# Moving projection 0's second part ahead of tile 7's scaling, and loading the first attention unit in two halves, in a one-core transformer layer

### What is the reference?

```python
# first half: a spectral mixer
q, kv = fft(x_n @ W_q.T), fft(x_n @ W_kv.T)        # by head, each scaled to length 1; x_n = layernorm(x)
x = x + ifft(q * cumsum(kv)).real @ W_o.T
# second half: h0 = layernorm(x)
xa = rmsnorm(h0, ln1_w)
q, k, v = xa @ Wq.T, xa @ Wk.T, xa @ Wv.T          # 16 heads of 16, causal softmax(q k / 4) v
attn = attention(q, k, v) @ Wo.T
mod = 0.1 * tanh(attn @ A)
h = rmsnorm(h0, ln2_w)
gate = silu(h @ W_in.T + mod * (h @ A) @ B)
return x + h0 + (gate * (h @ W_up.T)) @ W_down.T
```

### Which lines change?

It has two parts.

1. `rest_of(0)` (DVE) and `second_part(0)` (ACT) are taken out of their place behind tile 7's scaling and put ahead of it: on DVE in turn 8 between `multiply(6)` and `unit(7)`, on ACT in turn 8 behind `scale_u(4)` and ahead of `first_part(1)`.
2. `load_stacks(0)` issues four DMAs of 192 KB in place of two of 384 KB: q and k of heads 0 and 1 on the new semaphore `first_heads`, then q and k of heads 2 and 3 on `stacked[0]`. Use 0 waits for the first two, use 8 for the others.

For units 1 to 7 the condition `n == (0 if u else G // 2 * QT)` is n == 0, as before: they wait for both of their DMAs ahead of their first product.

```diff
-SPLIT_TURNS = {NT: (0, 1), NT + 1: (2,), NT + 2: (3,)}
+SPLIT_TURNS = {NT: (1,), NT + 1: (2,), NT + 2: (3,)}
@@ load_stacks(unit), SP
+                if unit == 0:
+                    for heads, landed in ((slice(0, G // 2), first_heads), (slice(G // 2, G), stacked[0])):
+                        cols = slice(heads.start * BANK, heads.stop * BANK)
+                        for w, place in enumerate((q_stack[0:KROWS, c, g, heads, :], k_stack[0:KROWS, g, c, heads, :])):
+                            sp.dma_start(place.rearrange("p h n -> p (h n)"),
+                                         spread[w, c, :, g, :, cols].rearrange("s d n -> d s n")).then_inc(landed, 16)
+                    return
@@ use_ring(use), PE
-                if n == 0:
+                if u == 0 and n == 0:
+                    pe.wait_ge(first_heads, 16 * STACK_LOADS)
+                if n == (0 if u else G // 2 * QT):
                     pe.wait_ge(stacked[u], 16 * STACK_LOADS)
@@ the loop over turns, ACT
                 if 0 <= n - 4 < NT:
                     scale_u(n - 4)
+                if n == NT:
+                    second_part(0)
                 for part_n in CAST_SOON.get(n, ()):
                     first_part(part_n)
@@ the loop over turns, DVE
                     multiply(n - 2)
+                if n == NT:
+                    rest_of(0)
                 if 0 <= n - 1 < NT:
                     unit(n - 1)
```

More of the change, by code:

```diff
@@ L435, in seq_preln_kernel @@
         max_landed = [sem(f"max_landed{n}") for n in range(NU)]
-        stored = sem("stored")
+        stored, first_heads = sem("stored"), sem("first_heads")
         pe_spec, pe_speco, pe_m, pe_wu = sem("pe_spec"), sem("pe_speco"), sem("pe_m"), sem("pe_wu")
```

### Where does the old version spend its time?

The page is one execution under the profiler, slowest core; times in us unless marked ns, Lnnn a source line. Parts: engine busy times, 40 slices in busy tenths (PEclk is TensorE's granted clock), DMA queues, the critical chain, the costliest instruction groups (busy, mean ns, idle before and its releaser), DMA issues.

```text
span 272.2 us, 4741 instructions
## 1 busy us (share of the span) xinstructions
PE 257.7 (95%) x1610; PEld 151.0 (55%) x1610; DVE 188.6 (69%) x637; ACT 142.6 (52%) x253; POOL 50.1 (18%) x40
## 2 busy tenths in 40 slices
PE   3999979979999999999999999999999999999996
PEld 3666746533545444433433432324587777779995
DVE  3068999759998898999899999914575554435111
ACT  2243565664456865666666758697725554334000
POOL 0932420411524400000020079200000000000000
PEclk9999999999999999999999999999999999999999
DMA  6950003599684472081120000000000000000111
GB/s 183 341 192 2 1 0 108 179 349 304 183 269 134 116 198 76 5 262 38 57 104 2 2 1 2 2 2 0 1 2 0 1 2 0 0 0 22 39 47 52
DMA packets 15824, 22.32 MB, mean 82 GB/s; under 512 B 1640, under 2 KB 12872, under 8 KB 15800
## 3 DMA queue, kind: packets, MB, share of 16 engines
q1 hardware_dynamic: 15800, 22.01, 25.9%
HBM read 14.37 MB, written 7.34 MB: 80 GB/s over the span
## 4 chain that ended last, share of the span: by engine, by line
PE 75%; DVE 12%; issue 5%; DMA 3%; ACT 3%; POOL 1%; SPq 0%; DVEq 0%; ACTq 0%; POOLq 0%
PE pair L882 14%; PE pv L792 11%; PE bank L746 11%; PE pair L761 10%; PE bank L928 8%; PE pair L636 3%; DVE junk L1301 3%; PE pv L882 3%; PE pair L767 2%; PE pair L698 2%; DMA k_stack<-spread 2%; PE bank L807 2%; ACT region_a L1080 1%; PE pv L698 1%; PE pair L892 1%
## 5 line engine op out<-in xcount | busy, mean ns | idle before, releaser
L1301 DVE CUSTOM_DVE_ANT_0 junk<-bank,cst 128x512 bf16<-128x512 f32 (+1 forms) x192 | 95.1, 554 | 9.3 <-PE bank L746 9.0
L1080 ACT ACTIVATE region_a<-pair 128x1024 f32<-128x1024 f32 (+3 forms) x96 | 73.4, 810 | 31.3 <-PE pair L767 22.4
L746 PE MATMUL bank<-k_stack,q_stack 96*128 96x512 bf16 (+1 forms) x192 | 50.1, 330 | 1.9 <-DMA k_stack<-spread 1.5
L761 PE MATMUL pair<-q_stack,k_stack 99*128 99x512 bf16 (+3 forms) x192 | 48.9, 327 | 0.7 <-ACT region_a L1080 0.6
L792 PE MATMUL pv<-region_a,vals 128*32 128x512 f32 (+3 forms) x384 | 40.9, 498 | 0.1
L746 PEld LDWEIGHTS bank<-k_stack,q_stack 96*128 96x128 bf16 x192 | 16.6, 96 | 39.4 <-DVE mpart L1301 27.3
L761 PEld LDWEIGHTS pair<-q_stack,k_stack 99*128 99x128 bf16 x192 | 17.9, 98 | 17.0 <-ACT region_a L1080 7.4
L767 PE MATMUL pair<-later_b,ident_b 128*128 128x128 bf16 x128 | 24.9, 219 | 0.0
L928 PE MATMUL bank<-w_down_hi,hidden 128*128 128x256 f32 x128 | 23.0, 282 | 0.0
L1117 ACT ACTIVATE vals<-pair 128x512 f32<-128x512 f32 x16 | 9.6, 598 | 22.3 <-PE pair L892 22.3
L928 PEld LDWEIGHTS bank<-w_down_hi,hidden 128*128 128x128 f32 x128 | 19.8, 189 | 0.0
(11 more groups left out here) (154 smaller groups left out, 406.4 us busy)
## 6 DMA issues: line engine op xcount, KB each, us to landing
spread<-region_c SPq DMA_DIRECT2D x8, 384.0 KB, 4.8
q_stack<-spread SPq DMA_DIRECT2D x8, 384.0 KB, 4.0
k_stack<-spread SPq DMA_DIRECT2D x8, 384.0 KB, 4.6
spread<-region_c SPq DMA_DIRECT2D x8, 256.0 KB, 4.3
x_t<-in_xt SPq DMA_DIRECT2D x2, 512.0 KB, 7.4
region_b<-in_x SPq DMA_DIRECT2D x2, 512.0 KB, 8.8
spread<-region_c SPq DMA_DIRECT2D x8, 128.0 KB, 4.2
region_c<-in_wdown_t SPq DMA_DIRECT2D x2, 512.0 KB, 7.0
```

Of the source, the lines that this page charges most:

```text
L746: nc.tensor.matmul(bank[use % RING][:, 0:keys], q_stack[0:KROWS, c, g, j, i % QT * P:(i % QT + 1) * P], k_stack[0:KROWS, g, k, j, 0:keys], ...
L761: last = nc.tensor.matmul(pair[m % 2][:, e, 0:BANK - q0], k_stack[0:KROWS + MROWS, g, b // QT, j, b % QT * P:(b % QT + 1) * P], q_stack[0: ...
L1080: nc.scalar.activation(probs[:, m % PRING, :, 0:columns], pair[m % 2][:, :, 0:columns], ACT.Exp, scale=HD ** -0.5).then_inc(exp_ready, 1)
L1301: nc.vector.tensor_tensor_reduce(junk[:, use % RING, 0:keys], bank[use % RING][:, 0:keys], cst[:, mask:mask + keys], 1.0, LOWEST, ALU.add, ...
```

### What were the times without the change?

| | |
|---|---|
| median of 3 timed runs | 274.82 us (274.42 to 274.98) |
| the profiled execution | 274.52 us, of it 272.2 us span |
| PE busy | 257.7 us (95% of the span) |
| DVE busy | 188.6 us (69%) |
| ACT busy | 142.6 us (52%) |
| POOL busy | 50.1 us (18%) |
| granted PE clock | 1.00 in every slice |
| chain that ended last | PE 75%, DVE 12%, issue 5%, DMA 3%, ACT 3%, POOL 1% |

### Faster or slower?

Change in run time: -0.48%.

The changed kernel ran at a median of 274.01 us (273.28 to 274.40, 17 runs), the kernel before beside it at 274.98 us (274.42 to 276.17, 17 runs). The ratio is 0.9952, 95% interval 0.9942 to 0.9963: faster by 0.48%, or 1.3 us of 274.98, between 1.0 and 1.6. (The two medians lie 0.97 us apart, the two means 1.27.) The forecast was 1.25 us less and 273.5.

A forecast was written before the change was run, and what follows sets the result against it. PE was taken as full but for a 1.5 us wait for `k_stack` at use 0. Overlapping gains of 0.88 and 1.08 us, capped at 1.25, taken from 274.52 and 274.82 gave 273.5 us, range 272.9 to 274.7.

The forecast's parts named there:

- The wait and its chain: PE's 1.5 us wait for `k_stack` at use 0, traced through POOL's late third parts, six stores and SP's load.
- The bound of 1.46 us: Most that can be won at use 0: PE starts at 56.92, `whole_values(1)` modelled as ending at 55.46.
- Cover on DVE and ACT: Part 1's moved work: 0.7 us cover on DVE before `cumulate(7)`; ACT's next first part 0.15 to 0.2 us later.
- POOL's 1.16 us cut to 0.88 by the stores' bytes: POOL finishes 1.16 us sooner; stores at 345 GB/s let the load go out only 0.88 us sooner.
- The half sooner by 1.08 us: Part 2: k's first half lands 1.08 us sooner, with 393 kB fewer ahead of its last byte at 365 GB/s.
- part 2 alone 1.08: Claim that part 2 without part 1 would bring 1.08 us, no more than the 1.25 that pass.
- The cap by `norm_u(7)` and `scale_u(7)`: Next due on DVE and ACT behind use 0: of 1.46 us some 1.25 pass, mean of 1.19 and 1.29.
- Two more issues cost nothing: SP's queue: two more issues take about 1.25 us, later loads come up to 0.4 us later, no cost.
- 0.85 us of room at use 16: Unit 1's stack would still land 0.85 us ahead of PE's use of it (65.2 against 64.35).
- The offset kept to the end: After tile 7's copy all shifts together: 1.25 us sooner, kept at 90 us and at the end.
- The absolute time: Whole kernel: 273.5 us, between 273.27 and 273.57 from two base times; own range 273.0 to 274.0, chance 0.69.

The follow-up runs named there:

- e5: Kernel before, with six 128x512 matmuls on a block of ones while PE waits for its first weights: 273.59 us, ratio 0.9935 to the kernel before.
- e6: Changed kernel with six matmuls on a block of ones ahead of the first weights: 272.28 us, ratio 0.9887 to the kernel before.
- e3: Changed kernel with part 2 alone, projection 0's rest and second part at their old places: 274.24 us, ratio 0.9970 to the kernel before.
- e4: Kernel before, with unit 0's stacks loaded from a block of zeros ahead of all stores: 274.03 us, ratio 0.9960 to the kernel before.
- e8: Changed kernel with six matmuls at the start and tile 7's deviation and scaling earlier on ACT: 272.23 us, ratio 0.9880 to the kernel before.
- e10: Changed kernel with tile 7's deviation and scaling earlier on ACT, no matmuls at the start: 273.11 us, ratio 0.9918 to the kernel before.
- e7: Changed kernel without part 1, with six matmuls on ones at the start: 272.60 us, ratio 0.9897 to the kernel before.
- e11: Changed kernel without part 1, with tile 7's deviation and scaling earlier on ACT: 273.67 us, ratio 0.9944 to the kernel before.
- e9: Changed kernel with unit 0 loaded head by head, eight DMAs of 96 KB in place of four of 192 KB: 275.37 us, ratio 1.0006 to the kernel before.
- e12: Changed kernel with tile 7's deviation and scaling earlier on ACT and 24 matmuls of 128x128 at the start: 273.57 us, ratio 0.9930 to the kernel before.

### Why was the prediction right, and where it was not?

The size came out: 1.25 us foretold, 1.22 by the stretch, 1.27 by the body, 1.31 between e5 and e6, 1.3 by the ratio. Its steps in turn:

- *The wait and its chain.* Right. It is what went. The bound of 1.46 us was 0.16 short: use 0 came 1.62 sooner.
- *Cover on DVE and ACT.* Right: `cumulate(7)` at 46.25 on the old scale, the next first part 0.15 us later.
- *POOL's 1.16 us cut to 0.88 by the stores' bytes.* Right in kind, and 0.81 in size. The load went out at 50.74 on the old scale, 0.07 us later than worked out.
- *The half sooner by 1.08 us.* The term that was mis-sized. The half of k landed 2.9 us behind its issue, the whole 4.5: 1.6 us. I divided the bytes by the 365 GB/s of 57 to 62 us and called that the loads' stretch. It is not this load's: k had landed at 56.79. Where unit 0's load ran, the kernel before moved less (the last number is GB/s):

```profile
53.00:54.00 1.00, 1.00 (x6) 0.83 (x6) 0.80 (x2) 0.66 (x2) 0.10 (x1) 1.00 0.90 180
54.00:55.00 1.00, 1.00 (x7) 0.83 (x6) 0.83 (x3) 0.42 (x2) 0.00 (x0) 1.00 1.03 344
55.00:56.00 1.00, 0.46 (x3) 0.03 (x1) 0.27 (x2) 1.00 (x5) 0.39 (x1) 1.00 0.96 273
```

At the mean of 266 GB/s the 393 kB are 1.48 us, most of the 1.6. Why the rate is lower there no run shows. The missing 0.5 us did no harm, because the cap lay in front of it, but that is the cap's merit and not the sum's, and it turned the sentence "part 2 alone 1.08" wrong: e3 reaches the full cap.
- *The cap by `norm_u(7)` and `scale_u(7)`.* Right, and shown from two sides: e4 with the stack long there stops at the same 13.93, and e8 and e10, with tile 7's deviation (on which `norm_u(7)` waits) and `scale_u(7)` moved, go 0.4 us below it.
- *Two more issues cost nothing.* Right for the changed kernel, but not for the reason given. I put 0.85 us of room at use 16 and found 1.2 to 1.6. What I did not see is that part 1 pays for part 2 there: without it e7 and e11 waited 0.16 and 1.06 us. By the prediction part 1 would have been worth 1.25 - 1.08 = 0.17 us beside part 2, and all of that at use 0.
- *The offset kept to the end.* Right: 213.6 us behind the copy in both traces.
- *The absolute time.* 273.5 against 274.01, which is inside the stated 272.9 to 274.7 but 0.01 past the forecast's own 273.0 to 274.0. The gain was counted from about 274.75, between the profiled execution and a median of three runs, and beside the changed kernel the one before stood at 274.98. That is 0.23 of the 0.51 us; the other 0.28 is that the medians lie 0.97 apart and not 1.25, where single executions of one kernel spread by 1.1 and 1.75.

The first half of k was there 1.6 us sooner behind its issue than the whole, and each quarter of e9 landed sooner still (96 KB in 2.3 to 2.6 us). But an issue cost SP 0.60 us, the same for 96, 192 and 384 KB. With one issue of 98 kB every 0.64 us the queue can hand out no more than 154 GB/s, and the last quarter landed at 56.44 + 2.5 = 58.9 where the last half had landed at 53.91 + 3.0 = 56.9. The Trainium skill ("DMA: Bandwidth & Descriptors", section "Rules for kernel authors") says to join small transfers and that two to disjoint halves of the partitions are not worth issuing apart. This case's halves are by columns, and its trace bears out the first rule at four pieces and not at two: what decided was that the user can begin with the first piece, and how long the issuing queue was busy.

What stays open: how often the kernel of part 2 alone waits at use 16 (three traces: no listed wait, 0.16 and 1.06 us), e11's slow load of k, and e12's slow half.

### What carries over to other kernels?

When a wait goes, look at once for what was due next on every engine that follows: here two instructions of 0.2 and 0.6 us held at 1.22 us what had brought the first use forward by 1.62, and having them sooner gave another 0.4. Splitting a load so that its first user starts sooner pays as long as nothing stands close behind it in the issuing queue; count the issues by their own duration and follow them to the next load, not only to the end of the transfer. And take differences of a microsecond from a fixed event inside the trace, not from the span: here two spans of 272.2 and 272.1 hid a gain of 1.2 us.

### What the hardware did that I had not expected

The first 32 matmuls of 128x128 in f32 run at two rates that differ by a factor of two. Busy time by engine, granted clock, DMA share and GB/s of two stretches of the changed kernel's trace:

```profile
8.00:9.00 1.00, 1.00 (x7) 1.00 (x7) 0.00 (x0) 0.00 (x0) 1.00 (x1) 1.00 1.00 336
9.00:10.00 1.00, 1.00 (x6) 1.00 (x6) 0.00 (x0) 0.36 (x1) 1.00 (x1) 1.00 1.08 379
```

and of the kernel before:

```profile
8.00:9.00 1.00, 1.00 (x11) 1.00 (x10) 0.00 (x0) 0.13 (x1) 1.00 (x1) 1.00 0.97 335
```

The granted clock stands at 1.00, the level of 2.4 GHz, in all three, yet PE does 11 of these matmuls in one microsecond or 6 to 7: 3.76 us for 16 is 0.235 us each, 1.80 for 16 is 0.11. PE had been idle until 4.1 to 4.7 us in these traces. By when it reaches the faster rate differs from one execution to the next, and the first projection starts at 10.40 to 11.80 us in the nine traces without matmuls at the start and at 8.98 to 10.30 in the five with them (e5 to e8, e12). The matmuls on ones do not settle it either: behind them the first 16 took 2.12, 2.25, 3.49, 2.88 and 3.20 us (e5 to e8, e12), and 3.65 to 3.76 without. What they bring on this kernel is 1.8 us (e5 against before, 0.65%, 0.40 to 0.89), against 1.3 for the change itself (0.48%, 0.37 to 0.58), for a few matmuls in time that was idle.

A DMA's issue on SP was not always 0.6 us either: behind e7's six stores the issue of unit 1's q took 1.55 us, and behind e3's 1.22. What holds an issue there no run shows.
